# Delta rule: the second walk placed directly behind its matrices, the first half's head normalisation and mix moved into and behind it

**Profiler page.** How to read it: one execution, slowest core, us unless ns; L and a number is a source line. 1 busy time by engine, 2 the same in 40 slices (tenths; PEclk the granted TensorE clock), 3 DMA queues, 4 the chain that set the end, 5 groups by cost and what they waited for, 6 DMA issues and landing times.

```text
span 635.1 us, 17628 instructions
## 1 busy us (share of the span) xinstructions
PE 449.1 (71%) x7544; PEld 262.6 (41%) x7544; DVE 415.5 (65%) x811; ACT 299.4 (47%) x694; POOL 141.9 (22%) x249
## 2 busy tenths in 40 slices
PE   4778788894999998887429816739846677766455
PEld 2433343331333223342319813424545577465243
DVE  6786478784788988942324444679978997401597
ACT  2615466773688887866004315643432514023133
POOL 4013232303012211314423434107001700000020
PEclk9958699997799999989559975969968756765679
DMA  3599202099020000000136820000000000000002
GB/s 95 166 200 201 37 3 79 24 166 284 1 39 6 4 13 2 3 2 20 37 93 202 251 79 1 2 2 2 2 2 3 5 4 4 2 5 4 0 2 66
DMA packets 46835, 33.53 MB, mean 53 GB/s; under 512 B 9510, under 2 KB 44070, under 8 KB 46630
## 3 DMA queue, kind: packets, MB, share of 16 engines
q1 hardware_dynamic: 45734, 30.18, 19.1%
q0 software_dynamic: 1024, 2.23, 1.0%
HBM read 20.21 MB, written 11.80 MB: 50 GB/s over the span
## 4 chain that ended last, share of the span: by engine, by line
PE 39%; DVE 27%; ACT 13%; issue 7%; DMA 7%; SPq 5%; POOL 1%; DVEq 0%; ACTq 0%
PE ps L663 8%; PE ps L644 6%; DVE mx L855 5%; ACT PR L761 5%; DVE mt L1823 4%; DVE Mp L1825 3%; PE ps L613 3%; PE ps L1092 3%; DMA QS<-MT 3%; PE ps L1117 2%; PE ps L1512 2%; PE ps L1593 2%; SPq L308 1%; DVE bst L242 1%; DMA KS<-Dk 1%
## 5 line engine op out<-in xcount | busy, mean ns | idle before, releaser
L855 DVE TENSOR_REDUCE mx<-ps 128x2 f32<-128x1024 f32 (+3 forms) x160 | 172.4, 1114 | 53.4 <-PE ps L619 32.8
L761 ACT ACTIVATE PR<-ps 128x512 f32<-128x512 f32 (+3 forms) x384 | 167.4, 489 | 72.2 <-PE ps L644 69.1
L663 PE MATMUL ps<-PR,VX 128*9 128x256 f32 (+4 forms) x1408 | 98.9, 355 | 5.4 <-ACT OT L775 3.3
L644 PE MATMUL ps<-QS,KS 51*128 51x512 bf16 (+3 forms) x384 | 67.9, 350 | 25.4 <-DMA QS<-MT 13.0
L613 PE MATMUL ps<-KS,QS 48*128 48x512 bf16 (+3 forms) x384 | 66.6, 355 | 12.4 <-DVE mx L855 7.3
L513 POOL TENSOR_SCALAR_AFFINE_SELECT PR<-PR 128x512 f32<-128x512 f32 x64 | 40.8, 637 | 100.4 <-ACT PR L761 100.3
L644 PEld LDWEIGHTS ps<-QS,KS 51*128 51x128 bf16 x384 | 18.8, 94 | 90.0 <-ACT PR L761 65.6
L663 PEld LDWEIGHTS ps<-PR,VX 128*9 128x9 f32 x1408 | 21.2, 89 | 42.6 <-issue 17.9
L270 PE MATMUL ps<-ident,XN 128*128 128x128 f32 x48 | 11.6, 395 | 33.9 <-ACT XN L1250 18.1
L619 PE MATMUL ps<-maskW,eyeW 64*128 64x128 bf16 (+1 forms) x512 | 33.7, 223 | 0.0
L619 PEld LDWEIGHTS ps<-maskW,eyeW 64*128 64x128 bf16 x512 | 26.7, 106 | 14.1 <-issue 4.4
(11 more groups left out here) (270 smaller groups left out, 884.7 us busy)
## 6 DMA issues: line engine op xcount, KB each, us to landing
W1s<-in_L_ffn_W_dram SPq DMA_DIRECT2D x16, 256.0 KB, 3.5
W2s<-in_L_ffn_W_dram SPq DMA_DIRECT2D x16, 256.0 KB, 4.4
QS<-Dq SPq DMA_DIRECT2D x6, 384.0 KB, 6.0
KS<-Dk SPq DMA_DIRECT2D x6, 384.0 KB, 9.5
Dq<-QP SPq DMA_DIRECT2D x4, 384.0 KB, 5.6
Dk<-KP SPq DMA_DIRECT2D x4, 384.0 KB, 6.1
BT<-places SPq DMA_DIRECT2D x4, 288.0 KB, 4.0
X<-in_L_attn_x_dram SPq DMA_DIRECT2D x4, 256.0 KB, 4.0
```

Of the source, the lines that this page charges most:

```text
L644: nc.tensor.matmul(sbank(r + j)[:, 0:w], KS[rows, 2 * b + kb // QB, g, a, kb % QB * P:(kb % QB + 1) * P], QS[rows, 2 * b + c, g, a, QH - w ...
L663: mm = nc.tensor.matmul(bank(PVB)[32 * e:32 * e + HD + 1, 512 - w + lo:512 - w + lo + n_q], VX[:, b * BPB + kb, 4 * g + e, :], PR[:, tile_ ...
L761: nc.scalar.activation(PR[:, k % SLOTS, e, 0:w], sbank(r)[:, 0:w], ACT.Exp).then_inc(a_sr, 1)
L855: nc.vector.tensor_reduce(o, x, AX.X, ALU.max, negate=True).then_inc(a_vr, 1)
```

**Starting point.**

- median of 3 runs: 636.36 us (635.92 to 643.1)
- the profiled execution: 636.84 us, span 635.1 us
- busy over the span: PE 71%, DVE 65%, ACT 47%, POOL 22%
- 524.8 to 536.0 us: PE 8.66 us busy, DVE 9.97, ACT 3.69, granted clock 0.59
- 536.0 to 546.3 us: PE 4.07, DVE 7.25, ACT 3.15, clock 0.90
- 546.3 to 553.0 us: PE 6.70, DVE 0.00, ACT 1.20, clock 0.64
- 553.0 to 584.0 us (second walk): PE 22.70, DVE 1.38, ACT 7.22, clock 0.63
- 584.0 to 600.0 us: PE 4.58, DVE 10.24, ACT 4.56, clock 0.54
- 600.0 to 635.0 us: PE 21.09, DVE 26.85, ACT 11.94, clock 0.87

**Task.**

```python
def _gated_delta_rule(q, k, v, beta, gk):
    def step(S, inp):
        qt, kt, vt, bt, gt = inp
        S = S * jnp.exp(gt)[..., None, None]
        u = bt[..., None] * (vt - jnp.einsum('bhk,bhkv->bhv', kt, S))
        S = S + jnp.einsum('bhk,bhv->bhkv', kt, u)
        ot = jnp.einsum('bhk,bhkv->bhv', qt, S)
        return (S, ot)
    _, o = jax.lax.scan(step, S0, (qT, kT, vT, bT, gT))
    return jnp.moveaxis(o, 0, 2)
...
q = _l2norm(q)
k = _l2norm(k)
o = _gated_delta_rule(q, k, v, beta, gk)       # 4 heads, 24 keys, 48 values
g = (xs @ W_g).reshape(b, l, H, DV)
o = o * jax.lax.rsqrt(jnp.mean(o * o, axis=-1, keepdims=True) + EPS) * g_norm_w
o = o * (g * jax.nn.sigmoid(g))
y = o.reshape(b, l, VALUE_DIM) @ W_so
y = jnp.concatenate([y, jnp.swapaxes(zs, 1, 2)], axis=-1)
return y @ W_out
```

**Modification.** TensorE takes the second walk directly behind the second half's step products, and both mixes behind it. ScalarE copies all of the second half's solutions without a stop, takes the first half's output norms behind the walk's fourth chunk, and copies the first mix behind the walk, ahead of the second half's norms. VectorE forms the second half's step matrices before the first half's `heads_out`, and does both additions at the end. The second mix uses banks 0 and 1 instead of 2 and 3, and waits for the last states instead of the first mix's additions.

```diff
--- before.py
+++ after.py
@@ -1443,8 +1443,8 @@
                 outputs(pe, k)
             solve_products(pe, 1)
             step_products(pe, 1)
+            state_steps(pe, 1)
             mix_heads(pe, 0)
-            state_steps(pe, 1)
             mix_heads(pe, 1)
 
         def project_chunks(pe, hf):
@@ -1583,21 +1583,24 @@
                 if c % 8 == 7:
                     mm.then_inc(c_o, 1)
 
+        def mix_bank(hf, b):
+            return bank((2, 0)[hf] + b)
+
         def mix_heads(pe, hf):
             pe.wait_ge(c_ot, hf + 1)
-            pe.wait_ge(c_age, 4 * hf + 4 if hf else 8)
+            pe.wait_ge(c_age, 8)
             for b in range(B):
                 if hf:
-                    pe.wait_ge(c_fx, b + 1)
+                    pe.wait_ge(c_s[b], NC)
                 for j, x in enumerate((OT0, OT1)):
-                    mm = nc.tensor.matmul(bank(2 + b), WS[:, j, :],
+                    mm = nc.tensor.matmul(mix_bank(hf, b), WS[:, j, :],
                                           x[:, b * HC:(b + 1) * HC, :].rearrange("p n t -> p (n t)"),
                                           start=j == 0, stop=j == 1)
                 mm.then_inc(c_y, 1)
             for b in range(B):
                 pe.wait_ge(c_ye, 2 * hf + b + 1)
                 for j in range(4):
-                    o = bank(2 + b)[:, j * P:(j + 1) * P]
+                    o = mix_bank(hf, b)[:, j * P:(j + 1) * P]
                     c0 = b * S + hf * HT + j * P
                     nc.tensor.matmul(o, YT[:, b, j * P:(j + 1) * P], Wou[:, 0, :], start=True, stop=False)
                     mm = nc.tensor.matmul(o, ZS[:, c0:c0 + P], Wou[:, 1, :], start=False, stop=True)
@@ -1640,14 +1643,14 @@
                 copy_states(act, k)
             for g in range(2):
                 copy_outputs(act, 0, g)
-            copy_solutions(act, 1, 0, 4)
-            output_norms(act, ca, 0)
-            copy_solutions(act, 1, 4, NR)
-            copy_mix(act, 0)
+            copy_solutions(act, 1, 0, NR)
             for k in range(HC, NC):
                 copy_states(act, k)
+                if k == HC + 3:
+                    output_norms(act, ca, 0)
                 if k % 8 == 7:
                     copy_outputs(act, 1, (k - HC) // 8)
+            copy_mix(act, 0)
             output_norms(act, ca, 1)
             copy_mix(act, 1)
 
@@ -1719,7 +1722,7 @@
                 act.wait_ge(c_y, 2 * hf + b + 1)
                 if hf:
                     act.wait_ge(c_f, b + 1)
-                nc.scalar.activation(YT[:, b, :], bank(2 + b), ACT.Copy).then_inc(c_ye, 1)
+                nc.scalar.activation(YT[:, b, :], mix_bank(hf, b), ACT.Copy).then_inc(c_ye, 1)
 
         def newton(v, y, x, w):
 
@@ -1752,10 +1755,10 @@
             normed_keys(dve, v, 1)
             take_steps(dve, 0)
             systems(dve, v, 1)
+            take_steps(dve, 1)
             heads_out(dve, v, 0)
-            take_steps(dve, 1)
+            heads_out(dve, v, 1)
             add_out(dve, 0)
-            heads_out(dve, v, 1)
             add_out(dve, 1)
 
         def normed_keys(dve, v, hf):
@@ -1861,7 +1864,7 @@
                 dve.wait_ge(c_f, 2 * hf + b + 1)
                 k0 = b * BPB + hf * 4
                 x = X[:, k0:k0 + 4, :].rearrange("p k d -> p (k d)")
-                nc.vector.tensor_tensor(x, bank(2 + b), x, ALU.add).then_inc(c_fx, 1)
+                nc.vector.tensor_tensor(x, mix_bank(hf, b), x, ALU.add).then_inc(c_fx, 1)
 
         cctx.close()
```

**After the run.** New time over old: 0.9914, so faster.

Over 20 runs of each, the changed kernel took 633.32 us (median) and the kernel before 637.82 us. The ratio is 0.9914, with a 95% interval of 0.9887 to 0.9942: 5.5 us faster by the ratio (3.7 to 7.2). The profiled execution took 627.58 us, with a span of 625.8 us. It is the fastest of its 20, and 2.7 us of its distance to the profile before arise ahead of the change: the transposition that ends the second half's inverses begins at 526.85 us before and at 524.13 after, and no code ahead of it was changed. All times in the table are therefore counted from that instruction.

A forecast was written before the change was run, and what follows sets the result against it. One chain was taken to bound the kernel where the change acts: step products, walk, normalisation, mix. 15.3 - 1.5 - 2.0 - 3.3 = 8.5 us faster, from 636.4 to 627.9 us, range 624.0 to 632.0.

The forecast's parts named there:

- the step products need no pause: Ahead of the second walk: ScalarE copies all solutions before any norm, so the 1.47 us pause goes; products end near 540.0, not 541.45.
- 15.3 us of earlier start: Second walk starts near 540.6 instead of 555.86, without the pause, the wait behind head normalisation and the first mix ahead.
- 3.5 us given back: Inside the second walk: 1.5 us for losing its rested, fast TensorE start, plus 2.0 us for the first half's norms.
- 2.0 us for the norms' table loads: In the walk: norms stop ScalarE 3.1 us when states must be copied; TensorE's outputs hide about a third, leaving 2 us.
- without the rested, fast start: In the walk: its 28.3 us began on a rested, fast TensorE; losing that start adds 1.5 us.
- 3.3 us lost: Between walk and second mix: first mix's products and last copy precede the norms' loads, making 15.0 us instead of 11.7.
- way to the other side: Walk wholly at half clock with gaps every chunk adds 10 us, norms' wait 4, first mix 2: 637 us; over 2% slower 0.01.
- The end is as before: Behind the second mix: the kernel's end was expected unchanged, with the first mix hidden beside VectorE.

**Why the prediction was wrong where it was.**

The forecast was a gain of 8.5 us, to 627.9 us (624.0 to 632.0). The direction held, but the time, 633.32 us, lies outside the range; the traces show a gain of 6.6 us and the runs one of 5.5 (3.7 to 7.2).

**Main cause of the measured outcome.** The second walk no longer waits for VectorE's normalisation of the first half and for the first mix, and starts 12.4 us earlier. Of this, 2.9 us are lost in the walk, because it now runs without a stock of instructions, and 3.0 us behind it, because ScalarE takes the first mix's copies ahead of the second half's norms: 12.4 - 2.9 - 3.0 = 6.5, against 6.6 in the traces (78.5 to 72.0 us behind the start of the inverses' transposition, with rounding).

**The step that failed: "the step products need no pause", hence 15.3 us of earlier start.** The pause of 1.47 us in the step products was laid to ScalarE's copies of the solutions. It is TensorE running out of instructions. The profile before marks the pause "issue", not "ACT". The products just behind it needed the fourth of six copies, done at 535.45, 2.6 us ahead of the pause; the last 64 of 256 needed all six, done at 539.19, still within the pause. These are ScalarE's copies before the change:

```profile
534.88 0.57 ACT L1695 ACTIVATE Wd<-ps 128x480 f32<-128x480 f32 x1 [0.41 <-PE ps L1512]
...
538.44 0.75 ACT L1695 ACTIVATE Wd<-ps 128x480 f32<-128x480 f32 x2
```

After the change it is there unchanged, 1.47 us, and a second one of 1.50 us comes right behind the walk's first few products: together 3.0 us, against 2.9 by which the start was mis-sized (15.3 - 12.4). All three of the gaps around the step products stand 128 products apart, which with their weight loads are the 256 instructions of one 16 KB packet. With half of the second half's step products left out, those gaps shrank to 0.3 and 0.1 us and the walk's first state came 3.0 to 3.5 us earlier, while TensorE was busy for almost as long (3.7 us instead of 4.1).

**The walk itself: forecast 3.5 us given back, measured 2.9, but not in the parts that were named.** The 2.0 us for the norms' table loads were wrong: replaced by plain copies, they left the walk as long as it was (31.5 us from the first state copy, with them 31.1 and 31.6), because ScalarE then only waited for TensorE. That holds where TensorE stands in a gap anyway: when it was held ahead of the walk, and so had instructions in stock, it waited 1.37 us for ScalarE behind those loads. The other part, put at 1.5 us "without the rested, fast start", was too small and had half the reason. The kernel before stood still ahead of the mix and then ran a mix of few, long instructions; meanwhile the next instructions came in, and 219 products, more than three chunks, went through without a gap. After the change the walk follows hundreds of short instructions with nothing in stock. With a wait added that held it 2.5 to 3.0 us longer ahead of the walk, TensorE needed 29.5 us for it instead of 31.6 to 32.1, and the walk ended between 0.1 us earlier and 1.0 us later, although its first chunks ran at 1.2 GHz. So the clock was not the main thing that the start was worth: within the walk TensorE makes 125 products in 4 us at 2.4 GHz and 126 to 131 at 1.2 GHz.

**Behind the walk: forecast 3.3 us lost, measured 3.0.** The mechanism was right: the first mix's last copy at 577.75 and a table load behind it stand ahead of the second half's norms. With the second half's norms put ahead of the first mix's copies on ScalarE, the 13.8 us up to the second mix became 10.8, and the kernel took 0.9774 of the time before (0.9705 to 0.9844) instead of 0.987 (0.980 to 0.994) on the same chip; in the traces the stretch from the walk's end to both additions lost 4.5 to 5.3 us. That is more than 3 us. In that kernel's trace the second mix's products also shrink from 5.12 to 3.70 us, at a granted clock of 1.00, against 0.72 over the changed kernel's second mix. TensorE had worked until 0.8 us ahead of them there, and stood idle for 5.4 us in the changed kernel; that this made the difference is read from the one trace and was not tried by itself.

**The other side, and the end.** The forecast's way to the other side, 637 us, built on issue gaps at every chunk; they came at every second one, and gaps were already at the same pace in the later part of the walk before. "The end is as before" held: both spans end 29.7 us behind the last block's first instruction. 

**The level.** 1.5 us of the miss is no mechanism: the forecast took 8.5 us from 636.4 us, and the kernel before took 637.82 over 20 runs. The rest adds up in the traces: 8.5 - 3.0 for the start + 0.6 for the walk + 0.3 behind it = 6.4 us, against 6.6. Between their 6.6 us and the runs' 5.5 us lies the scatter of both kernels, 627.6 to 636.9 us for the changed one; where it comes from was not looked into. That the gaps are the supply of instructions is shown by their place, 128 products apart whatever the data's times, by one packet for each, and by the two edits that moved them: fewer instructions, and a pause ahead. Why a packet is of use only 2.1 to 2.9 us after it moved, and whether another limit of TensorE's sequencer adds to that, stays open.

**What to carry to other kernels.**

Where an engine's chain shows "issue" at even distances, count instructions, not work: a stretch of very short instructions runs at the pace of their supply, so that here earlier data, a faster clock or a relieved neighbour engine changed little or nothing, while a pause ahead of it is partly free. When work is moved out of such a pause, price the walk without its stock of instructions. And when moved work lands on an engine ahead of a short step that another engine waits for, put that short step first; here one line of ScalarE's list, moved by one place, was worth 4.5 to 5.3 us in the traces, nearly as much as the whole change (6.6).

**What the runs showed of the hardware that was not expected.**

- TensorE's instruction supply: blocks of 16 KB came every 3.4 to 4.2 us in the step products and the walk of the changed kernel's first profile, with gaps of 1.5 to 1.9 us at full clock and 0.9 to 1.4 later. After a pause the next products went through without a gap: 219 in the kernel before, behind the mix, and 258 where TensorE had been held for 4.5 us ahead of the walk.
- Half as many 32x32 products, on two bands, took nearly as long as all of them on four: 126 took 3.7 us, 256 took 4.1 us of TensorE's time.
- The same eight 512-column products took 3.70 us (granted clock 1.00) with 0.8 us of idleness ahead of them, and 5.12 to 6.78 us (0.72 to 0.54) behind 5.4 us of idleness, in five profiles.
